# A decoder layer on one core: one value product in another bank, stacked halves and query sums earlier in their steps, an output projection and the count of tiles later

### What is the reference?

```python
# causal self-attention: 16 heads of 128
k, q, v = (einsum('ihd,bpd->biph', W, x) for W in (W_K, W_Q, W_V))
scores = einsum('biph,biqh->biqp', k, q)
attn = softmax((scores * mask - 1e10 * (1 - mask)) / sqrt(128))
out = einsum('df,bqf->bqd', W_O, heads_of(einsum('biqp,biph->biqh', attn, v)))
...
# cross-attention to 256 context rows: 16 heads of 16, RMS-normed q and k
q = rms_norm(linear(x, q_w, q_b), norm_q_w)
k_img = rms_norm(linear(ctx_img, k_img_w, k_img_b), norm_k_img_w)
out = linear(attention(q, k_img, v_img), o_w, o_b)
...
# mixture of 8 experts, the best 2 for each token
weights, selected = top_k(softmax(x @ gate_w + gate_b), 2)
h = gelu(einsum('nd,edf->enf', x, w1) + b1)
out = einsum('ne,end->nd', comb, einsum('enf,efd->end', h, w2) + b2)
```

### Which lines change?

No arithmetic changes. Six edits:

1. `z_bank`: the value product of the last pair's step 7 is written to `ps_v`. It waits for the context keys to have left that bank (`k_ready`) and no longer for the `z_lo` before it. Output projection 5, the next in `ps_v`, waits for the last `z_lo` in place of `k_ready`. On ACT the last `z_hi` goes ahead of two copies of xT.
2. On ACT the stacked halves of batch 1 are read at the head of their step.
3. Query units 2 and 3 stand one step earlier on PE (11 and 13), `q_squares` too (13 and 15), and `q_add` one step earlier and ahead of `x_max` (12 and 14).
4. The fourth output projection moves from step 50 to 51, and the signal for the second root with it.
5. The first gate logits are written to the other stack bank; output projections 4 and 6 no longer wait for the selection.
6. `count_tiles` comes behind the first tile's splits and the copy of `xgT`.

The diff, cut:

```diff
-        XO_AT = (47, 48, 49, 50, 64, 65, 81, 82)
+        XO_AT = (47, 48, 49, 51, 64, 65, 81, 82)
...
+        def z_bank(p, st):
+
+            return ps_v if is_last(p) and st == 7 else ps_z
+
         def gate_bank(r):
-            return ps_stack[0] if r == 0 else ps_gate
+            return ps_stack[1] if r == 0 else ps_gate
...
-                if not fill:
+                ps = z_bank(p, st)
+                if is_last(p) and st == 7:
+                    pe.wait_ge(s["k_ready"], TT)
+                elif not fill:
                     pe.wait_ge(s["zlo_ready"], i)
...
                 if is_last(p) and t == 5:
-                    pe.wait_ge(s["k_ready"], TT)
+                    pe.wait_ge(s["zlo_ready"], 8 * p + 8)
...
                 if b >= 2:
                     pe.wait_ge(s["x2t_evac"], b)
-                    pe.wait_ge(s["sel_ready"], 1)
+                    if t % 2 == 1:
+                        pe.wait_ge(s["sel_ready"], 1)
...
-                if i in (12, 14):
-                    q_unit((i - 8) // 2)
+                if i in (11, 13):
+                    q_unit((i - 7) // 2)
...
+            z_high(PAIRS - 1, 7)
             xt_evac(0)
             xt_evac(1)
-            z_high(PAIRS - 1, 7)
...
                 b, h = i // XH, i % XH
+                if b == 0 and h - 1 in STACK_AT[1]:
+                    stack_read(8 + STACK_AT[1].index(h - 1))
...
-                if i in (14, 16):
-                    q_squares(i - 10)
+                if i in (13, 15):
                     q_squares(i - 9)
-                if b + 1 < B and h - 1 in STACK_AT[b + 1]:
+                    q_squares(i - 8)
+                if 1 <= b < B - 1 and h - 1 in STACK_AT[b + 1]:
                     stack_read(8 * (b + 1) + STACK_AT[b + 1].index(h - 1))
...
+                if i in (12, 14):
+                    q_add((i - 8) // 2)
                 if i < ITEMS:
                     x_max(i)
...
-                if i in (13, 15):
-                    q_add((i - 9) // 2)
                 if i - 1 in XO_AT:
                     xo_add(XO_AT.index(i - 1))
-                if i in (49, 51):
+                if i in (49, 52):
                     dve.sem_inc(s["stats_ready"], 1)
...
             for e in range(EARLY):
-                if e == 0:
-                    count_tiles()
                 h_splits(e)
                 xgt_evac(e + 3)
                 if e == 0:
+                    count_tiles()
                     w2_low(1)
```

More of the change, by code:

```diff
@@ L662, in pv @@
                 pe.wait_ge(s["pt_evac"], i + 1)
-                if not fill:
+                ps = z_bank(p, st)
+                if is_last(p) and st == 7:
+                    pe.wait_ge(s["k_ready"], TT)
+                elif not fill:
                     pe.wait_ge(s["zlo_ready"], i)
-                mm(ps_z[:, 0:S], V[:, 2 * b, hh * DH:(hh + 1) * DH], PT[st % 2][:, 0:S], start=True, stop=False)
-                mm(ps_z[:, P:S], V[:, 2 * b + 1, hh * DH:(hh + 1) * DH], PT[st % 2][:, S:S + P],
+                mm(ps[:, 0:S], V[:, 2 * b, hh * DH:(hh + 1) * DH], PT[st % 2][:, 0:S], start=True, stop=False)
+                mm(ps[:, P:S], V[:, 2 * b + 1, hh * DH:(hh + 1) * DH], PT[st % 2][:, S:S + P],
                    start=False, stop=True).then_inc(s["pv_done"], 1)
@@ L1061, in z_high @@
                 act.wait_ge(s["pv_done"], 8 * p + st + 1)
-                A(z_hi[:, hh, b * S:(b + 1) * S], ps_z[:, 0:S], ACT.Copy).then_inc(s["zhi_ready"], 1)
+                A(z_hi[:, hh, b * S:(b + 1) * S], z_bank(p, st)[:, 0:S], ACT.Copy).then_inc(s["zhi_ready"], 1)
             def exps(p, st, first_pair):
@@ L1383, in z_low @@
                 cols = slice(b * S, (b + 1) * S)
-                v.tensor_tensor(z_lo[:, hh, cols], ps_z[:, 0:S], z_hi[:, hh, cols].bitcast(f32), ALU.subtract)\
+                v.tensor_tensor(z_lo[:, hh, cols], z_bank(p, st)[:, 0:S], z_hi[:, hh, cols].bitcast(f32), ALU.subtract)\
                     .then_inc(s["zlo_ready"], 1)
```

### Where does the old version spend its time?

How to read it: one execution, slowest core, us unless ns; L and a number is a source line. 1 busy time by engine, 2 the same in 40 slices (tenths; PEclk the granted TensorE clock), 3 DMA queues, 4 the chain that set the end, 5 groups by cost and what they waited for, 6 DMA issues and landing times.

```text
span 602.3 us, 12690 instructions
## 1 busy us (share of the span) xinstructions
PE 544.7 (90%) x3906; PEld 473.5 (79%) x3906; DVE 364.1 (60%) x1142; ACT 312.8 (52%) x856; POOL 169.2 (28%) x280
## 2 busy tenths in 40 slices
PE   2899999999999999999989899998879999999930
PEld 2689989898998989899878566655469999999930
DVE  6075565646556565655576766776586556656545
ACT  1355454545545455454546777755643645545523
POOL 5131212213121231300544689140720100000353
PEclk9999999999999999999999999989989999999985
DMA  8740040502204050182000000020211534444224
GB/s 272 262 185 27 22 172 17 192 17 110 92 24 174 17 192 0 53 344 108 2 2 1 1 2 4 3 72 2 105 53 50 206 148 175 183 177 174 59 80 124
DMA packets 18405, 58.77 MB, mean 98 GB/s; under 512 B 3169, under 2 KB 7521, under 8 KB 13761
## 3 DMA queue, kind: packets, MB, share of 16 engines
q1 hardware_dynamic: 14048, 38.00, 17.4%
q10 hardware_dynamic: 1728, 12.58, 5.4%
q0 software_dynamic: 2592, 7.74, 3.8%
HBM read 35.83 MB, written 22.41 MB: 97 GB/s over the span
## 4 chain that ended last, share of the span: by engine, by line
PE 78%; DVE 9%; issue 4%; POOL 3%; ACT 2%; DMA 2%; DVEq 1%; POOLq 0%; ACTq 0%; SPq 0%
PE bank L608 13%; PE bank L610 13%; PE bank L609 13%; PE bank L941 6%; PE bank L665 5%; PE bank L647 4%; PE bank L655 4%; PE bank L827 3%; PE bank L666 2%; PE bank L646 2%; PE bank L765 2%; PE bank L843 2%; DVE w_lo L1611 2%; PE bank L693 1%; PE bank L787 1%
## 5 line engine op out<-in xcount | busy, mean ns | idle before, releaser
L1298 ACT ACTIVATE hT<-bank,b 128x128 f32<-128x128 f32 x152 | 53.4, 367 | 66.4 <-PE bank L941 63.2
L941 PE MATMUL bank<-xgT,w 128*128 128x128 f32 x608 | 71.7, 276 | 0.5 <-issue 0.5
L941 PEld LDWEIGHTS bank<-xgT,w 128*128 128x128 f32 x608 | 70.0, 193 | 1.0 <-issue 1.0
L608 PE MATMUL bank<-xT_hi,wqk_hi 128*128 128x512 f32 x128 | 56.4, 441 | 11.0 <-DVE wqk_lo L1353 11.0
L1069 ACT ACTIVATE Pr<-Sm,nmax 128x128 f32<-128x128 f32 x64 | 25.8, 403 | 71.1 <-DVE nmax L1362 71.0
L1362 DVE CUSTOM_DVE_ANT_0 Sm<-bank,mask 128x128 f32<-128x128 f32 (+1 forms) x128 | 40.9, 356 | 34.2 <-PE bank L647 34.0
L1497 DVE TENSOR_REDUCE xnmax<-bank 128x2 f32<-128x512 f32 x64 | 43.8, 689 | 24.5 <-PE bank L806 23.6
L610 PE MATMUL bank<-xT_hi,wqk_lo 128*128 128x512 f32 x128 | 51.2, 400 | 0.0
L609 PE MATMUL bank<-xT_lo,wqk_hi 128*128 128x512 f32 x128 | 50.8, 397 | 0.0
L608 PE MATMUL bank<-w_hi,hT_hi 128*128 128x256 f32 x152 | 45.2, 297 | 5.5 <-DVE hT_lo L1624 5.4
L1162 ACT ACTIVATE xPT<-bank 128x512 f32<-128x512 f32 x64 | 37.6, 596 | 19.5 <-PE bank L827 19.2
(11 more groups left out here) (244 smaller groups left out, 1510.2 us busy)
## 6 DMA issues: line engine op xcount, KB each, us to landing
w<-in_w ACTq DMA_DIRECT2D x12, 1024.0 KB, 6.3
w_raw<-in_w_attn SPq DMA_DIRECT2D x32, 256.0 KB, 3.6
x_slots<-w SPq DMA_DIRECT2D x8, 1024.0 KB, 5.5
y_slots<-w SPq DMA_DIRECT2D x7, 1024.0 KB, 7.4
w<-in_w SPq DMA_DIRECT2D x4, 1024.0 KB, 7.8
y_slots<-ys POOLq DMA_DIRECT2D x19, 128.0 KB, 2.1
xg<-x_slots SPq DMA_DIRECT2D x18, 128.0 KB, 2.1
xT_raw<-in_xT SPq DMA_DIRECT2D x2, 512.0 KB, 5.6
```

The lines of the kernel that those rows point to most:

```text
L608: mm(out, lh, rh, start=start, stop=False)
L941: last = mm(ps_h[f % 4][:, 0:P], w1[e % 2][:, c, f * P:(f + 1) * P], xgT[:, c, :], start=c == 0, stop=c == DC - 1)
L1298: A(hT[:, f, :], ps_h[f % 4][:, 0:P], ACT.Gelu_apprx_tanh, bias=b1[:, e, f:f + 1])\
```

### How long did it take before?

| what | value |
|---|---|
| median of 3 runs | 605.74 us (604.71 to 606.5) |
| the profiled execution | 604.01 us, span 602.3 us |
| mean granted TensorE clock | 0.974 |
| PE busy | 544.7 us (90%) |
| DVE busy | 364.1 us (60%) |
| ACT busy | 312.8 us (52%) |
| POOL busy | 169.2 us (28%) |

### What was expected?

TensorE, holding 78% of the chain of waits, was taken as the bound, gaining only where it idles or runs at low clock. Terms -2.0 - 1.3 - 0.5 - 1.0 + 0.9 = -3.9 gave 601.8 us; range 599.0 to 605.0.

### Faster or slower?

The kernel now needs 0.52% less time.

| | median | runs | beside the kernel before, same chip | ratio, 95% interval |
|---|---|---|---|---|
| changed kernel | 601.76 us (598.52 to 604.32) | 20 | 604.92 us (601.37 to 607.15, 20 runs) | 0.9948, 0.9929 to 0.9968 |

The change is faster by 3.2 us; the interval reaches from 1.9 to 4.3. The forecast was 3.9 less than the kernel before, and 601.8 us. That the medians agree to 0.04 us is partly luck: over 20 runs the kernel before has a median of 604.92 and not the 605.74 of the three runs that the forecast started from, so the gain itself is 0.7 smaller than forecast.

The account below looks back on a forecast made before the run.

Parts of the forecast that it names:

- five idle places: TensorE waits at self-attention's end (1.80), cross-attention's start (0.85 twice, 1.27), step 54 (0.78), first gate (1.05), first expert tile (1.89).
- The own bank, -2.0: End of self-attention: last value product waits only for copied probabilities, table load starts some 2.0 earlier; ends 0.9 and 2.75.
- Stacked halves, -1.3: Start of cross-attention: waits of 0.85 and 1.27 go, but GpSimd limits the gain to 1.3; ends 0.85 and 1.3.
- Output projection, -0.5: Step 54: most of the 0.78 for x_max goes, some idle stays, nothing counted for clock; ends 0 and 2.5.
- Gate, -1.0: First gate: an output projection runs in the 1.05 in which TensorE stood still; ends 0.9 and 1.05.
- Count, +0.9: First expert tile: the 1.89 goes, but TensorE waits for xg with low clock behind; ends -0.5 and +1.2.
- The clock did not stay up at the expert tile: Rival on the first expert tile: clock stays up, -0.5 in place of +0.9, total 600.4; chance 0.17.
- No transfer in the way: Rival at the first expert tile: xg does not block TensorE, count's move pays 3.4, total 597.5; chance 0.10.
- ScalarE blocked at the head of its steps: Rival in cross-attention: stacked reads wait for TensorE, 4.7 in place of -1.3, total 607.8; chance 0.05.
- Gains eaten by the next queue: Rival: self-attention and cross-attention gains shrink to 0.9 and 0.85, half the gate's passes, total 604.4; chance 0.10.
- The port lock: Rival at the first expert tile: VectorE's splits hold up GpSimd's scatters, then xg, 2.1 later, total 603.9; chance 0.03.

Follow-up runs that it names:

- stacked halves alone: Kernel before with only the stacked reads first on ScalarE and the query units a step earlier; 602.9 us, ratio 0.9979.
- gate bank alone: Kernel before with only the first gate's other bank and the dropped wait for the selection; 603.48 us, ratio 0.9957.
- later bias adds: Changed kernel with GpSimd's eight bias adds moved behind two of batch 2's stacked keys, just ahead of its query scaling; 599.26 us, ratio 0.9915.
- kernel with the count late: Kernel before with only the count of tiles moved behind the first splits; 606.39 us, ratio 1.0016.

### Why was the prediction right, point by point?

- **What bounds the kernel.** Four of the five idle places named were on the way to the end: removing them moved TensorE's lead forward, in the kernels with one edit too. The fifth, the 1.89 at the first expert tile, was not: TensorE gave the time back at the transfer of xg, as the prediction worked out itself.
- **The own bank, -2.0.** The start (314.45 forecast, 314.61 with 0.2 of it the lead at 300) and the step (-1.95) came out, the full clock included. So did the reason: the table load came 2.2 earlier, and q_tok 1.7. But half of the term, 1.06, is a low stretch that three of the five traces without this edit have (before, stacked halves alone, gate bank alone) and two lack. The forecast set the sum against one execution that had it. Averaged over these five the term is nearer to -1.5.
- **Stacked halves, -1.3.** Measured -1.2, bounded by GpSimd as argued: the scaling started at 352.00 in place of 354.97, of which 1.8 is the earlier gain. The new wait was forecast at around 1 and is 1.55. What the step left out is what may follow that wait: in four of five traces with a wait of 1.5 there, the clock fell right behind it, for 1.4 to 2.9 of the lead. That cost has no term in the sum; in the profiled execution the low stretch missing at 401 hid half of it, by luck. The prediction charged such a stretch to the wait for xg and not to this one, though it named both.
- **Output projection, -0.5.** Measured -0.23 in both traces, half of the term; the idle moved to z_tok, as said.
- **Gate, -1.0.** Measured -1.29 and -1.30, outside the ends of 0.9 to 1.05: the wait behind it shrank as well, by 0.26.
- **Count, +0.9.** Measured +0.92, +1.12, +1.03 (later bias adds) and, alone, +1.96. The parts came out too: -0.27 up to the transposes of xg (-0.15 forecast), +1.49 for the low stretch (1.4), and some 0.3 back at the second tile (0.33). The wait for xg was forecast at 3.2 and was 3.21; the low stretch followed it in all four traces with the count late and the transposes in front. The end of +1.2 was too low, since one stretch lasted 6.8.
- **Rivals.** The clock did not stay up at the expert tile in any of these four. But the argument given against that, a low stretch behind both waits near 1.8, doesn't hold in general: the 1.79 in the kernel with the count late and the 1.89 in the one with the gate bank had none behind them. No transfer in the way: excluded by 3.21 of wait. ScalarE blocked at the head of its steps: no wait of TensorE for a key there is over 0.28. Gains eaten by the next queue: true of the size at GpSimd and z_tok, which the terms had already; the sum given for this rival leaves out the output projection's -0.5, with which it is 603.9. The port lock: by the Trainium skill (SBUF — State Buffer, section "SBUF: two separate sides") a VectorE operation in its two-port mode would hold back GpSimd's scatters. The trace shows none held back: the two issued beside the splits, at 441.90 and 443.16, took 0.95 and 0.96, at the same distance as before (the 1107 ns are the first scatter's, at 417.4). Whether these splits use that mode no run here shows.

What stays open is when a low stretch comes. Ahead of the last 30 us all but one stand in or behind a wait of TensorE of 0.8 to 3.4, but the one of 10.2 had no wait over 0.37 ahead of it, and many waits, up to 1.89, had none behind them.

### What carries over to other kernels?

Ahead of a transfer that lands at a fixed time, a wait removed earlier pays nothing and can cost: first see what the engine meets next, and put work between. The same edit lost 0.9 with the blocked transposes in front of products that were nearly ready, and won 0.8 with them behind (and with one more edit, and no low stretch). And price the new wait that an edit leaves behind like the old one, the clock behind it included; compare two traces by the same instruction's start, since totals that scatter by 6 us hide edits of 1 to 2.

### What did the runs show that was not expected?

- A stretch at half clock cost 0.9 to 1.6 us of lead for each 3.4 of its length, but 0.45 at 448.7, where the transfer of xg lay behind it. The number of stretches between self-attention and the last 30 us went from none to four among traces of nearly equal kernels. The three kernels without any had a mean clock of 0.981 against 0.974.
- GpSimd, busy for 28% of the span by the page, set TensorE's pace at one place: it stood 1.34 for transposes ahead of eight adds that are needed only from step 48 on, and that made 1.1 of a wait at step 23. Moving these adds, 5.5 us in all, behind the scaling as well was not tried.
- SP spent 1.8 on loads of counts between the scatters' landing and the issue of xg, on the path; making these loads ahead of that wait was not tried.
